# A rebuilt front in a vision tower of one core: padded image pairs, keys in natural layout, folded projections, another order of router and context

## What was changed

The convolution makes tokens in the rows of PSUM at once (image columns as the stationary operand, the bias as a row of ones), so its turning falls away. Gamma, beta, the dense layer and the query, key and value weights are multiplied into one set of projections early (`fold`, `wf`, `bf`); the projections read the normalized patches. Two images share one 32-row strip of the scores: queries and probabilities are kept as zero-padded pairs, and two matmuls accumulate into one strip, so scores, probabilities and context fill one bank each instead of two. The context is divided by the softmax sum, in place of the probabilities. Keys and values lie beside each other and are copied together: 8 DMAs a quarter instead of 16. Keys and values of a quarter are made two quarters ahead; the fourth convolution stands at the end of quarter 0. The router of the quarter before is placed ahead of the context's turning. The router's weights take fewer VectorE operations. All expert weights are loaded from GpSimd's queue, eight experts behind the second quarter's image and eight behind the last convolution, instead of the sync engine's. The table of early tiles is made after the places of the last quarter instead of before its router. The diff's core:

```diff
-        QB = bank[0]
-        CONV = [bank[0], bank[2], bank[0], bank[0]]
-        TOKM, ATT = bank[1], bank[1]
-        VT, CTX = bank[2:4], bank[2:4]
-        SC, KB, VB = bank[4:6], bank[4], bank[5]
-        PT, X1T, CNT = bank[6], bank[6], bank[6]
-        NORM, H0T, LG, CTXT = bank[7], bank[7], bank[7], bank[7]
+        CONV = [bank[0], bank[1], bank[0], bank[0]]
+        ATT = bank[1]
+        VT = bank[2:4]
+        SC = bank[4]
+        KB = [bank[4], bank[5], bank[4], bank[4]]
+        PT, CTX, CTXT, CNT = bank[5], bank[5], bank[5], bank[5]
+        X1T, NORM, VB = bank[6], bank[6], bank[6]
+        LG, QB = bank[7], bank[7]
...
+        qpair = [sb(f"qpair{a}", [P, QT // (2 * IMG), 2, IMG]) for a in range(2)]
+        kvT = sb("kvT", [P, IMG, 2, IPQ])
+        kvflat = sb("kvblk", [P, HEADS * IMG * 2 * IPQ])
+        kvblk = kvflat[:, :].rearrange("p (n a i) -> p n a i", a=2, i=IPQ)
         vblk = sb("vblk", [P, IPQ, D])
...
+            def load_taps(h):
                 sp.dma_start(tapsum[:, :, 3 * h:3 * h + 3, :], taps[:, :, 3 * h:3 * h + 3, :]).then_inc(taps_in[h], 16)
+            load_taps(0)
             sp.dma_start(xcol[:, 0, 0:3, :], xmain[0, :, 0:3, :]).then_inc(x_first, 16)
...
-            load_experts(0, 2)
             for q in range(2, NQ):
                 sp.wait_ge(conv_ok, q - 1)
                 load_x(q, q % 2)
             def blocks(q):
-                sp.wait_ge(zeros, 2)
+                sp.wait_ge(zeros, 1)
                 sp.wait_ge(k_ok, q + 1)
-                sp.wait_ge(sc_ps, q)
+                sp.wait_ge(v_ok, q + 1)
+                if q:
+                    sp.wait_ge(sc_ps, q)
+                    sp.wait_ge(vt_ps, 8 * q)
                 for h in range(HEADS):
-                    sp.dma_start(kblk[DK * h:DK * (h + 1), h, :],
-                                 kT[DK * h:DK * (h + 1), :]).then_inc(kblk_in, 16)
-                sp.wait_ge(v_ok, q + 1)
-                sp.wait_ge(vt_ps, 8 * q)
-                for h in range(HEADS):
-                    sp.dma_start(vblkT[DK * h:DK * (h + 1), h, :],
-                                 vT[DK * h:DK * (h + 1), :]).then_inc(vblk_in, 16)
+                    sp.dma_start(kvblk[DK * h:DK * (h + 1), IMG * h:IMG * (h + 1), :, :],
+                                 kvT[DK * h:DK * (h + 1), :, :, :]).then_inc(kv_in, 16)
...
+            pool.wait_ge(x_in[1], 32)
+            load_experts(0, E // 2)
+            pool.wait_ge(conv_ok, NQ)
+            load_experts(E // 2, E)
...
+            def fold_dense():
+                ac.wait_ge(small_in, 80)
+                ac.activation(dwg[:, :], dw[:, :], ACT.Copy, scale=gam[:, 0:1]).then_inc(fold_ok, 1)
+                ac.wait_ge(fold_ps, 1)
+                ac.activation(dwgT, bank[7][:, 0:D], ACT.Copy).then_inc(fold_ok, 1)
+            def fold_projections():
+                ac.wait_ge(fold_ps, 2)
+                ac.activation(wf[:, 0:D], bank[6][:, 0:D], ACT.Copy, scale=SCALE)
+                ac.activation(wf[:, D:3 * D], bank[6][:, D:3 * D], ACT.Copy)
+                ac.activation(dbrow[:, :], bank[5][:, 0:D], ACT.Copy)
+                ac.activation(bf[:, 3:4], bank[4][:, 0:1], ACT.Identity, bias=dbcol[:, 0:1]).then_inc(fold_ok, 1)
+                ac.wait_ge(fold_ps, 3)
+                ac.activation(bf[:, 0:1], bank[4][:, 1:2], ACT.Copy, scale=SCALE)
+                ac.activation(bf[:, 1:3], bank[4][:, 2:4], ACT.Copy).then_inc(fold_ok, 1)
...
+                ac.activation(kvT[:, :, 1, :], KB[q][:, :].rearrange("p (n t) -> p n t", t=2 * IMG), ACT.Identity, bias=bf[:, 1:2]).then_inc(k_ok, 1)
...
+            def probs_out(q):
+                ac.wait_ge(pt_ps, q + 1)
+                for a in range(2):
+                    last = ac.activation(ppair[a][:, :, a, :], of_parity(PT, a), ACT.Copy)
+                last.then_inc(pt_ok, 1)
...
+            def normalize_context(q):
+                dve.wait_ge(ctx_ps, q + 1)
+                settled()
+                nc.vector.tensor_tensor(ctxs[:, :, :], CTX[:, :].rearrange("p (a d) -> p a d", d=DK),
+                                        srec[:, :].unsqueeze(2).to_broadcast([P, TPQ * HEADS, DK]),
+                                        ALU.mult).then_inc(ctxn_ok, 1)
...
+            patch_stats(0)
+            scales(TPQ, 2 * TPQ)
+            patch_stats(1)
+            dve.wait_ge(yn_ok, 1)
+            scales(TPQ, 2 * TPQ)
             for q in range(NQ):
+                if q:
+                    attention_stats(q - 1)
+                if q + 2 < NQ:
+                    dve.wait_ge(yn_ok, q + 2)
+                    patch_stats(q + 2)
                 shift_scores(q)
-                if q and q + 1 < NQ:
-                    patch_norm(q + 1)
+                if q:
+                    scales(0, 2 * TPQ if q + 2 < NQ else TPQ)
+                elif q + 2 < NQ:
+                    scales(TPQ, 2 * TPQ)
+                sum_probs(q)
+                normalize_context(q)
                 if q:
                     router_logits(q - 1)
-                normalize_probs(q)
-                if q:
+                    router_ranks(q - 1)
                     router_weights(q - 1)
                     list_places(q - 1)
-                if q == NQ - 1:
-                    early_tiles()
-                attention_norm(q)
+            attention_stats(NQ - 1)
+            scales(0, TPQ)
+            for t in range(TPQ):
+                last = nc.vector.tensor_scalar(x1[:, (NQ - 1) * TPQ + t, :], ATT[:, t * P:(t + 1) * P], mvb[:, t, 0:1],
+                                               rstdb[:, t:t + 1], ALU.subtract, ALU.mult)
+            last.then_inc(x1_dve, 1)
+            router_logits(NQ - 1)
+            router_ranks(NQ - 1)
+            router_weights(NQ - 1)
+            list_places(NQ - 1)
+            nc.vector.tensor_scalar(tail_row[:, :], base[0:1, NQ - 1, TPQ - 1, :], float(SKIP), None, ALU.add
+                                    ).then_inc(tail_row_ok, 1)
+            early_tiles()
...
-                    last = T.matmul(CONV[q][:, :], wconv[0:k, ch, :], xcol[0:k, s, ch, :],
-                                    start=(ch == 0), stop=(ch == CH - 1))
+                        pe.wait_ge(bias_in, 16)
+                        pe.wait_ge(bias_ones, 1)
+                    for t in range(TPQ):
+                        last = T.matmul(CONV[q][:, t * D:(t + 1) * D], xcol[0:k, s, ch, t * P:(t + 1) * P],
+                                        wconv[0:k, ch, :], start=(ch == 0 and t == 0),
+                                        stop=(ch == CH - 1 and t == TPQ - 1))
...
+                    for a in range(2):
+                        for c in range(4):
+                            n = 4 * t + c
+                            i = 2 * n + a
+                            last = T.matmul(SC[32 * c:32 * c + 32, t * P:(t + 1) * P], of_pair(qpair[a], n),
+                                            keys_of(i), start=(a == 0), stop=(a == 1))
...
+                pe.wait_ge(exp_ok, q + 1)
+                if q == 0:
+                    pe.wait_ge(k_ok, 2)
+                if q > 1:
+                    pe.wait_ge(idx_ok, q - 1)
+                transposes(PT, lambda t: sc[:, t * HEADS:(t + 1) * HEADS, :].rearrange("p h m -> p (h m)")
+                           ).then_inc(pt_ps, 1)
...
+            warm_up(24)
+            fold(1)
             conv(0)
-            tokens_out(0)
-            conv(1)
-            pe.wait_ge(dma_c, 160)
+            fold(2)
+            conv(1, range(0, 2))
+            fold(3)
+            conv(1, range(2, 5))
             norm_back(0)
-            tokens_out(1)
-            dense(0)
+            conv(1, range(5, CH))
             keys(0)
             values(0)
             queries(0)
+            norm_back(1)
             conv(2)
+            keys(1)
+            values(1)
             for q in range(NQ):
-                if q and q + 1 < NQ:
-                    tokens_out(q + 1)
                 scores(q)
-                if q == 1:
-                    conv(NQ - 1, range(0, 3))
-                value_fills(q, (0, 1, 2, 3))
+                value_fills(q, (6, 7) if q else range(8))
+                if q + 1 < NQ:
+                    queries(q + 1)
+                keep_clock((0, 0, 1, 2)[q])
+                probs_back(q)
+                keep_clock((0, 0, 1, 1)[q])
+                context(q)
                 if q:
-                    keep_clock(1 if q > 1 else 0)
                     x1_turned(q - 1)
-                if q == 1:
-                    conv(NQ - 1, range(3, 5))
-                value_fills(q, (4, 5))
+                residual(q)
                 if q:
                     router(q - 1)
-                value_fills(q, (6, 7))
-                if q == 1:
-                    conv(NQ - 1, range(5, 6))
-                keep_clock((0, 0, 3, 5)[q])
+                context_back(q)
+                residual_bias()
+                attention_out(q)
+                if q + 2 < NQ:
```

(185 more changed lines are left out.)

442 lines of the change are left out of this document (184 added, 258 removed).

## The program it belongs to

```python
xs = concatenate([x, right, left, down, up], axis=-1)        # x and its four shifts by one pixel
y = conv(xs, conv_w, stride 16) + conv_b                     # patches of 16x16x15 -> 128
y = (y - mean) * rsqrt(var + 1e-3) * gamma + beta
h = y @ dense_w + dense_b
q, k, v = h @ w_qkv.T                                        # 8 heads of 16, within one image of 16 tokens
h = layernorm(h + softmax(q k / 4) v @ w_o.T)
tw = routing(h)         # 4 groups of 4 experts: top 2 groups, top 2 experts of each, a second one dropped over 0.9
out = sum over e of tw[:, e] * ((silu(h @ W1[e]) * (h @ W3[e])) @ W2[e])
result = layernorm(h + out)
```

## Baseline

| | before |
|---|---|
| median of 3 runs | 343.07 us (342.62 to 346.04) |
| the profiled execution's own time | 345.49 us |
| its span in the profile | 343.7 us |
| TensorE busy | 262.7 us (76%) |
| VectorE busy | 169.0 us (49%) |
| ScalarE busy | 136.1 us (40%) |
| GpSimd busy | 151.1 us (44%) |
| first expert up-projection starts | 191.24 us |
| last one ends | 311.9 us |
| HBM traffic | 27.99 MB read, 12.40 MB written |

### Profiler output for the unedited kernel

The page is one execution under the profiler, slowest core; times in us unless marked ns, Lnnn a source line. Parts: engine busy times, 40 slices in busy tenths (PEclk is TensorE's granted clock), DMA queues, the critical chain, the costliest instruction groups (busy, mean ns, idle before and its releaser), DMA issues.

```text
span 343.7 us, 7272 instructions
## 1 busy us (share of the span) xinstructions
PE 262.7 (76%) x2094; PEld 211.8 (62%) x2095; DVE 169.0 (49%) x637; ACT 136.1 (40%) x222; POOL 151.1 (44%) x171
## 2 busy tenths in 40 slices
PE   0378797998894997597976489879999999998000
PEld 0133356756564675486543389869999999998000
DVE  0403305065959486379664244435555555554046
ACT  1001526517541852432120425535665555553032
POOL 8100000000017714751777778745666566666330
PEclk9998998999998999898798889999999999999755
DMA  6999728129395913100104413532333443332533
GB/s 192 300 302 347 251 54 328 58 49 253 121 319 143 405 45 80 51 24 3 48 15 82 107 49 67 82 52 41 49 49 49 54 53 49 52 51 26 129 131 122
DMA packets 37318, 40.24 MB, mean 117 GB/s; under 512 B 11220, under 2 KB 31218, under 8 KB 36912
## 3 DMA queue, kind: packets, MB, share of 16 engines
q1 hardware_dynamic: 27040, 33.96, 32.4%
q0 software_dynamic: 8384, 5.10, 11.1%
q10 hardware_dynamic: 1872, 0.91, 1.1%
HBM read 27.99 MB, written 12.40 MB: 118 GB/s over the span
## 4 chain that ended last, share of the span: by engine, by line
PE 44%; SPq 16%; DMA 14%; DVE 11%; ACT 7%; issue 5%; ACTq 2%; DVEq 0%; POOL 0%; POOLq 0%
PE bank L1291 18%; PE bank L1298 8%; SPq L335 6%; DMA wall<-in_xrim 6%; SPq L340 5%; PE bank L1151 4%; DMA vblkT<-vT 4%; PE bank L1071 4%; DMA wall<-sums_odd 2%; ACT vblk L577 2%; DMA sums_odd<-kblk,ids 2%; PE bank L1092 2%; PE bank L1158 2%; ACT rows L538 1%; PE bank L1109 1%
## 5 line engine op out<-in xcount | busy, mean ns | idle before, releaser
L451 POOL DMA_INDIRECT lists<-rows,idx x64 | 63.2, 987 | 129.5 <-DVE idx L888 111.0
L1291 PE MATMUL bank<-kblk 128*128 128x128 f32 x640 | 81.0, 281 | 7.1 <-ACT kblk L644 4.4
L1291 PEld LDWEIGHTS bank<-kblk 128*128 128x128 f32 x640 | 77.0, 197 | 8.6 <-issue 8.6
L644 ACT ACTIVATE kblk<-wall 128x1024 f32 x40 | 42.2, 1057 | 21.3 <-issue 18.2
L1071 PE MATMUL bank<-wall,wconv 128*128 128x512 f32 (+1 forms) x64 | 32.6, 654 | 17.4 <-DMA wall<-in_xmain 14.5
L634 ACT ACTIVATE vblkT<-bank 128x512 f32<-128x512 f32 x40 | 23.9, 597 | 51.5 <-PE bank L1291 51.5
L1298 PE MATMUL bank<-wall,vblkT 128*128 x320 | 42.7, 276 | 0.7 <-DVE vblkT L962 0.7
L1298 PEld LDWEIGHTS bank<-wall,vblkT 128*128 128x128 f32 x320 | 38.9, 192 | 1.1 <-issue 0.9
L486 POOL DMA_INDIRECT sums_even<-kblk,ids x20 | 31.3, 1563 | 10.1 <-POOL waited L485 4.2
L486 POOL DMA_INDIRECT sums_odd<-kblk,ids x20 | 31.2, 1562 | 9.8 <-issue 8.6
L958 DVE COPY kblk<-bank 128x128 f32<-128x128 f32 x40 | 11.7, 292 | 43.1 <-PE bank L1281 43.1
(11 more groups left out here) (195 smaller groups left out, 331.6 us busy)
## 6 DMA issues: line engine op xcount, KB each, us to landing
wall<-in_wexp SPq DMA_DIRECT2D x16, 768.0 KB, 7.7
wall<-in_xmain SPq DMA_DIRECT2D x3, 1536.0 KB, 10.6
kblk<-lists SPq DMA_DIRECT2D x40, 64.0 KB
wall<-in_taps SPq DMA_DIRECT2D x2, 960.0 KB, 8.5
wall<-in_xmain SPq DMA_DIRECT2D x2, 768.0 KB, 12.8
wall<-in_xrim SPq DMA_DIRECT2D x4, 384.0 KB, 13.8
sums_odd<-filler SPq DMA_DIRECT2D x1, 1088.0 KB, 5.5
kblk<-kT SPq DMA_DIRECT2D x32, 32.0 KB
```

The costliest lines, as they stand in the source:

```text
L451: pool.indirect_dma_start(out=lists, out_offset=bass.IndirectOffsetOnAxis(ap=idx[:, q, n:n + 1].bitcast(U32), axis=0), in_=rows[:, q * TPQ ...
L644: ac.activation(wcur[:, s, :], wall[:, bass.ds(e * WEXP, 2 * HID)], ACT.Copy).then_inc(wc_ok, 1)
L1291: last = T.matmul(bank[2 * s + c8 // HC][:, c8 % HC * P:(c8 % HC + 1) * P], wcur[:, s, c8 * P:(c8 + 1) * P], xT[:, s, :], start=True, stop ...
```

## Forecast, written ahead of the run

Up to the experts it took a loop of small steps, not an engine, as the old kernel's bound, and GpSimd's 48 scatters after the change. Experts start about 16 us earlier, adds and tail offset: 343 - 17 = 326 us, range 315 to 338.

## On the chip

Run time went down by 0.77%.

The changed kernel takes 340.98 us (median of 20 runs, 338.77 to 344.04) against 343.1 us (20 runs, 340.75 to 346.16). The ratio is 0.9923 with a 95% interval of 0.9898 to 0.9947: 0.8% faster, far less than forecast. Its profiled execution took 339.26 us, with a span of 337.1 us.

A forecast was written before the change was run, and what follows sets the result against it.

The forecast's parts named there:

- The start bound by DMA, quarters of 21 to 22 us: Before the experts: start stays DMA-bound, second quarter's rim landing at 26.9 us; middle quarters 21 to 22 instead of 30 us, VectorE-bound.
- The first list of places comes no earlier, at about 105 us: Ahead of GpSimd's scatters: fourth convolution in quarter 0 and streaming expert weights put the first list near 105 against 101.82 us.
- GpSimd's train without gaps, 61.5 us: Scatters of the first three quarters: 48 at 1.28 us without a gap, from about 105 to near 167 us.
- The routing of the last quarter is through by then, at an estimated 164 us: Before the expert stage: last quarter's routing done at an estimated 164 us, before the scatters end near 167 us.
- The expert stage itself unchanged: From the first weight copy at 190.04 us on: expert work hardly changes, 153 us to the end of the span.
- The sum: Whole kernel: experts start about 16 us earlier, adds and shorter tail offset each other; 343 - 17 = 326 us.
- late adds: At the kernel's end: the last scatters, late behind the queue, cost some 1 us of adds.
- a shorter tail: At the kernel's end: the shorter tail gives back as much as the adds cost, some 1 us.
- The likeliest loss named in the forecast: First block copies held back by streams: first list 125 us, train's end 187 us, kernel 347 us; slower given 0.08.

## Review

### Why the prediction was wrong: the train was named, its start was 12.7 us out

**Main cause.** In the changed kernel the expert stage starts when GpSimd's scatters of the first three quarters have landed: 48 of them, 1.28 us each, in a train without gaps. The change made the last list of places 16.5 us earlier, but the first scatter started at 117.66 us instead of 101.82 us, so the train was over at 179.56 us instead of 182.25 us, only 2.7 us earlier. With four more scatters in the train the experts started 5.5 us later; with the first list 6.9 us earlier (expert weights held back until the first block copies had landed) they started 6.9 us earlier. With that and with the counts placed earlier, the first list came at 105.72 us and the kernel took 328.48 us (ratio 0.9522 to the kernel before, 0.9432 to 0.9611), 17.4 us less than the kernel before on the same chip. So with the first list where the forecast had it, the gain came near the forecast 17 us, in part by luck: the train was over at 169.4 instead of 167 us, and the experts followed it after 5.5 us instead of the 8 us reckoned.

**The start bound by DMA, quarters of 21 to 22 us.** The quarters were about as short as forecast: 22.2 and 18.5 us instead of 30. That VectorE would bound them was wrong: it was busy 13.55 of 18.5 us, TensorE 17.48. The reason given for the start, that the second quarter's image rim lands at 26.9 us, no longer held either: the rim was there by 25.0 us, and TensorE was busy without a wait from 16.8 to 39.4 us.

**"The first list of places comes no earlier, at about 105 us".** This is the step that failed, the mis-sized term: it came at 117.66 us, 12.7 us later. The forecast spoke of weights streaming beside the block copies, but gave that no time of its own. It took 6.9 us, as holding the weights back showed: the copies landed 15.28 us after their last issue, TensorE stood still for 5.40 us, and the scores that followed took 3.57 instead of 1.96 us, at a mean granted clock of 0.53 instead of 1.00. The other part, 6.1 us, which the forecast did not name, was the order of TensorE's work: the counts of quarter 0 stood behind the next projections and six turnings of value blocks, while VectorE waited 6.04 us for them. With the counts alone moved ahead the first list came at 111.56 us and the kernel took 334.86 us (ratio 0.9732). Both edits together brought the first list 11.9 us earlier.

The Trainium skill, page "DMA: Bandwidth & Descriptors", section "Queues, rings and completion order", says that each DMA engine takes turns between the queues that have work for it, a packet at a time; the section "Issuing engines are not separate DMA queues" says that transfers from different issuing engines share the same 16 engines. The trace agrees as far as it goes: in the stretch from 44 to 59.1 us the DMA engines were busy 96% of the time at 270 GB/s, with the fourth image and the block copies in the sync engine's queue and the weights in GpSimd's. The fourth image's rim, ahead of the copies in their queue, landed 15.9 us after its issue, and 7.6 us after it when the weights were held back.

**GpSimd's train without gaps, 61.5 us.** Right: from 117.66 to 179.56 us, 61.9 us with the pause behind the last scatter.

**"The routing of the last quarter is through by then, at an estimated 164 us".** Right in order, 4 us early: the last list was done at 168.0 us, and the first expert matmul was still 16.6 us away.

**The expert stage itself unchanged.** Right: 152.5 us from the first up-projection to the end, in the first profiles of both kernels. Six further profiles, of the kernel before and of variants of the changed one, show 152.2 to 154.7 us.

**The sum.** Forecast: expert start 16 us earlier, 17 us in all, though late adds (1 us lost) and a shorter tail (as much gained) cancel, so its own terms give 16. It let the experts follow the train's end. In the traces that end moved by 182.25 - 179.56 = 2.7 us, and the stretch from it to the experts shrank from 9.0 to 5.1 us, since before the change the experts waited for the last list and not for the train: 2.7 + 3.9 = 6.6 us, which is 191.24 - 184.64. The profiled executions themselves lie 345.49 - 339.26 = 6.2 us apart, the medians 2.1 us; the other 4.1 us are where the two executions lie among those of their kernels. So the forecast's base, an execution 2.4 us over the median, was late too: a second profile of the kernel before, of an execution 4.2 us under its median, started its experts at 185.29 us. How the 2.1 us divide between front, expert stage and tail stays open. The likeliest loss named in the forecast (weight and image streams holding back the first copies, first list 20 us late, at 125 us) was at work, with 6.9 us.

Not tried: the place of the fourth convolution (7.15 us, whole, in quarter 0), and the weights on the sync engine's queue with the parameters loaded earlier. With only the queue undone the kernel took 342.36 us (ratio 0.988), since the folding of the weights then waited for a parameter load until 33 us.

### What to carry to other kernels

When a serial stage with a fixed rate (here 48 scatters of 1.28 us) comes to run without gaps, its first item sets its end: look for what delays that first item, not for what shortens the later stages. Two waits that are nearly level before a change (here routing at 178.6 and scatters at 178.4 us in one profile) cap its gain at their distance, unless both get shorter. A large stream moved to another queue can still meet the small copies that the first scores wait for (here it cost 6.9 us); holding it back until those copies had landed gave this back.

### What the runs showed of the hardware

Small transfers beside a stream landed late here: the first 64 KB block copies had all landed 15.28 us after their last issue, at 59.1 us, with eight experts' weights streaming from 25.0 us on; with these held back they had all landed by 48.4 us. A 10 KB parameter load on ScalarE's queue took 17.6 us instead of 9.6 us when two experts' weights, 768 KB each, were queued directly behind the second image on the sync engine's queue.

The wait cost TensorE some of its clock as well. First the scores behind the wait for the copies, then the scores with the weights held back (the columns are stretch; TensorE matmul, TensorE weight load, VectorE, ScalarE and GpSimd busy; granted clock; DMA share; GB/s):

```profile
59.10:62.70 3.60, 3.56 (x65) 2.96 (x65) 0.00 (x0) 1.27 (x2) 0.00 (x0) 0.53 0.02 5
```

```profile
53.20:55.20 2.00, 2.00 (x66) 1.80 (x65) 0.00 (x0) 0.69 (x1) 0.00 (x0) 1.00 1.01 422
```

After 5.40 us in which TensorE stood still, the 64 matmuls ran near the lower of the two levels, 1.2 GHz (0.53 of 2.4 GHz), and took 3.57 us; without the idle time they ran at 2.4 GHz and took 1.96 us.
